# Another place in the sequence for the four groups that TensorE gathers, and another semaphore for VectorE

**Profiler page.** The page is one execution under the profiler, slowest core; times in us unless marked ns, Lnnn a source line. Parts: engine busy times, 40 slices in busy tenths (PEclk is TensorE's granted clock), DMA queues, the critical chain, the costliest instruction groups (busy, mean ns, idle before and its releaser), DMA issues.

```text
span 984.0 us, 22052 instructions
## 1 busy us (share of the span) xinstructions
PE 754.1 (77%) x4750; PEld 604.3 (61%) x4822; DVE 661.5 (67%) x1590; ACT 368.2 (37%) x648; POOL 718.2 (73%) x762
## 2 busy tenths in 40 slices
PE   1744697667338888888777889988898898887888
PEld 1704572222137777777676778877786787776684
DVE  8577878878835555545577767877677777666555
ACT  3743596766413333333344433222222222222230
POOL 6777777777777777777777777777777777777750
PEclk9856795655669999999999999999999999999899
DMA  9576532333543333333444333232333233323223
GB/s 297 130 272 173 128 73 73 81 80 79 138 98 74 74 76 74 72 78 74 100 93 103 89 85 73 63 77 64 64 66 77 63 67 73 67 65 67 57 53 99
DMA packets 102661, 91.31 MB, mean 93 GB/s; under 512 B 73637, under 2 KB 78389, under 8 KB 102408
## 3 DMA queue, kind: packets, MB, share of 16 engines
q1 hardware_dynamic: 76144, 51.04, 19.6%
q0 software_dynamic: 24256, 37.31, 17.6%
q10 hardware_dynamic: 2136, 1.62, 0.6%
HBM read 72.00 MB, written 14.54 MB: 88 GB/s over the span
## 4 chain that ended last, share of the span: by engine, by line
PE 43%; issue 15%; POOL 11%; SPq 7%; DMA 7%; ACT 6%; DVE 5%; ACTq 4%; another core or an unknown queue 1%; DVEq 0%; POOLq 0%
PE pd L1002 17%; PE pc L985 13%; POOL ring L642 11%; DMA ring<-p_table,src_idx 3%; SPq L538 3%; PE pb L1015 3%; PE pc L877 3%; ACT r_sb L799 2%; ACTq L824 2%; PE pa L965 2%; PE pa L919 2%; DMA big_a<-zeros 2%; DMA xs<-x_stack 2%; SPq L524 2%; ACT r_sb L761 1%
## 5 line engine op out<-in xcount | busy, mean ns | idle before, releaser
L642 POOL DMA_INDIRECT ring<-p_table,src_idx x710 | 672.3, 947 | 216.6 <-issue 199.8
L1002 PE MATMUL pd<-hm 128*97 128x193 f32 x1564 | 387.6, 330 | 0.0
L985 PE MATMUL pc<-w3q,r_sb 128*128 128x96 f32 x1564 | 290.4, 269 | 87.8 <-ACT r_sb L799 42.4
L985 PEld LDWEIGHTS pc<-w3q,r_sb 128*128 128x128 f32 x1564 | 273.6, 193 | 127.4 <-issue 61.1
L799 ACT ACTIVATE r_sb<-pa 128x512 f32<-128x512 f32 x196 | 116.7, 596 | 445.7 <-PE pa L965 238.2
L1301 DVE TENSOR_TENSOR pc<-pc,ring 128x384 f32<-128x384 f32 x194 | 109.4, 564 | 209.1 <-PE pc L985 158.4
L1002 PEld LDWEIGHTS pd<-hm 128*97 128x97 f32 x1564 | 199.0, 167 | 0.3
L1204 DVE BATCH_NORM_STATS2 edge_st<-r_sb 96x512 f32 (+1 forms) x196 | 121.4, 675 | 36.2 <-ACT r_sb L761 34.8
L1015 PE MATMUL pb<-ring 128*128 128x288 bf16 x784 | 112.1, 294 | 15.7 <-DVE ring L1355 14.2
L1355 DVE TENSOR_TENSOR ring<-ring,pb 128x896 bf16<-128x896 f32 x112 | 117.0, 1079 | 0.0
L1280 DVE TENSOR_TENSOR hm<-hot_n,pb 128x384 f32<-128x384 f32 x196 | 106.9, 546 | 0.0
(11 more groups left out here) (125 smaller groups left out, 476.1 us busy)
## 6 DMA issues: line engine op xcount, KB each, us to landing
w3q<-q_table SPq DMA_DIRECT2D x782, 11.2 KB
ring<-p_table,src_idx POOLq DMA_INDIRECT x710
ln_buf<-p_table ACTq DMA_DIRECT2D x704, 0.4 KB
xs<-x_stack SPq DMA_DIRECT2D x98, 72.0 KB
x_stack<-ring SPq DMA_DIRECT2D x6, 980.0 KB
xs<-x_stack SPq DMA_DIRECT2D x98, 60.0 KB
ln_buf<-p_table SPq DMA_DIRECT2D x320, 0.4 KB
ring<-in_x_nodes SPq DMA_DIRECT2D x5, 480.0 KB, 9.0
```

Source lines behind the costliest of these rows:

```text
L642: nc.gpsimd.indirect_dma_start(out=ring[:, tile * C:(tile + 1) * C], out_offset=None, in_=table, in_offset=bass.IndirectOffsetOnAxis(ap=id ...
L985: last = nc.tensor.matmul(pc[:, j % 2, t * C:(t + 1) * C], r_sb[:, j % 2, t * TILE:(t + 1) * TILE], w3q[:, j, t, :], start=True, stop=True)
L1002: last = nc.tensor.matmul(pd[0:M1, j % 2, 0:HW], hm[:, j, t, WIN:HW], hm[:, j, t, :], start=(t == 0), stop=(t == n - 1))
```

**Old kernel.**

| | us |
|---|---|
| median of 3 runs | 984.2 (983.63 to 984.53) |
| the profiled execution, its time | 985.79 |
| the profiled execution, its span in the trace | 984.0 |
| busy in the span: TensorE / VectorE / ScalarE / GpSimd | 754.1 / 661.5 / 368.2 / 718.2 |
| GpSimd's gathers from the table, 710 of 947 ns | 672.3 |

**Reference program.**

```python
def _mlp(h, W, b, gamma, beta):
    h = jax.nn.relu(h @ W + b)
    mu = jnp.mean(h, axis=0)
    var = jnp.mean(jnp.square(h - mu), axis=0)
    return gamma * (h - mu) * jax.lax.rsqrt(var + EPS) + beta

h = jnp.maximum(_layernorm(x, axis=-1), 0.0)
node_feat = _mlp(h, W_node, b_node, g_node, beta_node)
edge_feat = _mlp(edge_attr, W_edge, b_edge, g_edge, beta_edge)
row, col = src, dst
message = jnp.concatenate([h[row], h[col], edge_feat], axis=1)
message = _mlp(message, W_msg, b_msg, g_msg, beta_msg)
agg = jax.ops.segment_sum(message, col, num_segments=6250)
out = x + agg + node_feat
```

**Change tried.** The NEAR groups are 130, 150, 170 and 187 in place of 186 to 189; the schedule in which TensorE builds their rows (groups 106 to 185) stays. GpSimd's list of groups changes with that. GpSimd no longer waits for each gather three groups later to count it up in `gathered`; VectorE waits on the four semaphores that the gathers themselves raise, and GpSimd waits, ahead of a gather, for the one four places earlier in its list.

```diff
-AHEAD = 3
-NEAR = tuple(range(FAR[0] - 4, FAR[0]))
+NEAR = (130, 150, 170, 187)
...
-            pool.sem_inc(gathered, RAW)
...
                 by_pool = pool_groups()
-                for n in range(len(by_pool) + AHEAD):
-                    if n < len(by_pool):
-                        g = by_pool[n]
-                        if g == node_slot:
-
-                            pool.wait_ge(q_stored, 16 * NQ)
-                        if g == splits_slot:
-
-                            pool.wait_ge(stack_stored, 16 * len(STACK))
-                        wait(pool, pre_added, slot_freed(g))
-                        gather(g, p_table, gather_done[n % 4])
-                    m = n - AHEAD
-                    if m >= 0:
-                        pool.wait_ge(gather_done[m % 4], 64 * (m // 4) + 16 * tiles(0, by_pool[m]))
-                        pool.sem_inc(gathered, 1)
+                for n, g in enumerate(by_pool):
+                    if g == node_slot:
+
+                        pool.wait_ge(q_stored, 16 * NQ)
+                    if g == splits_slot:
+
+                        pool.wait_ge(stack_stored, 16 * len(STACK))
+                    wait(pool, pre_added, slot_freed(g))
+                    if n >= 4:
+
+                        pool.wait_ge(gather_done[n % 4], 64 * (n // 4))
+                    gather(g, p_table, gather_done[n % 4])
...
                     if g in NEAR:
-                        dve.wait_ge(near_made, (g - NEAR[0] + 1) * TPG)
-                        rows = near[:, (g - NEAR[0]) * (TPG * C):(g - NEAR[0] + 1) * (TPG * C)]
+                        k = NEAR.index(g)
+                        dve.wait_ge(near_made, (k + 1) * TPG)
+                        rows = near[:, k * (TPG * C):(k + 1) * (TPG * C)]
...
                     else:
-                        dve.wait_ge(gathered, g + 1 - far_before(g))
+                        if g >= RAW:
+                            m = g - RAW - far_before(g)
+                            dve.wait_ge(gather_done[m % 4], 64 * (m // 4) + 16 * tiles(0, g))
...
-        "src_near": src[NEAR[0] * GROUP:(NEAR[-1] + 1) * GROUP].reshape(len(NEAR), GROUP),
+        "src_near": _np.stack([src[g * GROUP:(g + 1) * GROUP] for g in NEAR]),
```

More of the change, by code:

```diff
@@ L253, in graph_layer @@
         gather_done = [sem(f"gather_done{k}") for k in range(4)]
-        gathered = sem("gathered")
         far_in = [sem(f"far_in{k}") for k in range(len(FAR))]
```

**Predicted.** GpSimd's gathers were taken to set the pace from about 735 us to the end. An earlier last add (6.3 us) plus TensorE's smaller backlog (2 us) made about 8 us, giving 976.2 us, between 973.8 and 981.5.

**Effect.** Change in run time: -0.5%.

| | before | after |
|---|---|---|
| median of 20 runs, us | 984.2 | 979.48 |
| lowest to highest, us | 983.63 to 986.28 | 975.34 to 985.18 |
| runs below 977 us / above 982 us | 0 / 20 | 6 / 5 |
| profiled execution: time / span, us | 985.79 / 984.0 | 976.5 / 974.7 |

The ratio after to before is 0.995, with a 95% interval of 0.9934 to 0.9967: faster by 0.5%, 4.7 us. The spread of these runs has grown from 2.7 to 9.8 us. The profiled execution after is one of the quick ones, so its trace tells where the time goes when all goes well; the profiled execution before lies 1.6 us above its median.

What follows compares the result with a forecast made beforehand.

Steps and rivals of the forecast that it cites:

- From about 735 us on the gathers set the pace of the old kernel, and the places decide: Loop from about 735 us to the end: GpSimd's gathers set the pace, adds wait 22.2 us; places matter more.
- The semaphores are worth about 0.1 us: VectorE's waits for gathers: exchanging the counter on GpSimd's queue for the gathers' own semaphores is worth about 0.1 us.
- The last add comes at about 954.8 and the last sum 2 to 3 us behind it: End of loop: last add at about 954.8 instead of 961.10 gives 6.3 us; last sum's lag falls from 5.04 us.
- VectorE and TensorE then do their backlog while GpSimd goes on: From group 185, whose rows come 15 us sooner at about 922: backlog done during GpSimd's remaining gathers; about 8 us altogether.
- The range of 973.8 to 981.5 us: Whole kernel: 976.2 us predicted, between 973.8 and 981.5; faster by over 0.2% 0.88, within 0.2% 0.05.
- The strongest way to the other side, TensorE at its lower clock in the output matmuls, with 986.5 us: Six output matmul pairs of 1.72 us take twice that, 10.3 us more, end near 986.5; slower by over 0.2% 0.07.

**Why the prediction was right in its direction and too large in its gain.**

The change takes 4.7 us from the median, 984.2 to 979.48 us, because the four groups that TensorE gathers no longer stand together at 186 to 189, behind the last group for which the loop had to wait. It takes no more, because the end then hangs on how soon the loop itself gets to group 185: at 922.73 us in a run of 976.5 us, at 930.63 in one of 982.56 (the new places with the old counter). On the way there its pace is that of SyncE's issue of row loads, which is shown between groups 110 and 140, where the loop went from 3.95 to 3.54 us for a group once some of these loads were left out.

- **From about 735 us on the gathers set the pace of the old kernel, and the places decide.** The places do: with the new places and the old counter the kernel took 978.05 us, with the old places and the new semaphores 984.1 us, and the 22.2 us that the adds waited for the counter between 735 and 938 us are gone. But 735 us is 115 us too early. The first add of that stretch that waited for a gather is that of group 167, and from 140 to 166 the old loop took (842.20 - 734.16) / 26 = 4.16 us for a group at its own pace, much as the new one (4.20 us). Groups 166 and 167 in VectorE's timeline before:

```profile
842.20 0.57 DVE L1301 TENSOR_TENSOR pc<-pc,ring 128x384 f32<-128x384 f32 x1 [1.68 <-issue]
849.54 0.57 DVE L1301 TENSOR_TENSOR pc<-pc,ring 128x384 f32<-128x384 f32 x1 [3.41 <-POOLq L671]
```

- **The semaphores are worth about 0.1 us.** Right as far as it can be measured: 1.0002 (0.9986 to 1.0018) for them alone. In GpSimd's program the count for group 185 stands behind the gathers of group 194, the last of which ran from 949.71 us on; the add still started at 937.25, 0.13 us after the last landing. So the queue was that far ahead of the gathers, and the counter followed the landing at once.
- **The last add comes at about 954.8 and the last sum 2 to 3 us behind it.** Right in the quick run that was profiled: 954.38, and 2.43 us behind. 961.10 - 954.38 = 6.72 us and 5.04 - 2.43 = 2.61 us make up the whole 9.3 us between the two profiled spans, 984.0 and 974.7. In the late run they were 957.85 and 5.03 us.
- **"VectorE and TensorE then do their backlog while GpSimd goes on."** This is the step that was mis-sized: about 8 us were forecast for the median, 4.7 us came; only a quick run, at 976.5 us, comes near the 976.2 that were forecast. It took for granted that the loop is at group 185 by the time its rows are there, and gave the loop's own pace no term. The rows are there at 918.60 + 2.41 = 921.01 us, as forecast (about 922). The loop is there at 922.73 in a quick run, 1.7 us behind them, so there is nothing to spare at that group; a late run with the same places added it at 930.63. That the two nearly meet in a quick run is luck, since the forecast worked out only one of them. From there the late loop needs 27.2 us for the ten groups left (930.63 to 957.85), and the last gather lands at about 954.3, so the loop must be at 185 by about 927. Each microsecond later than that is lost, and up to 2.6 us more with it, since the clock-keeping matmuls (1.67 us of matmuls whose results nobody reads) then stand in the way again. The trace of before could have shown it: 19 more groups at 4.16 us from 842.20 give an estimate of 921 us for group 185 without any wait for gathers. And its SyncE issued almost without a pause, with 1.7 us of waits in all from 735 to 925 us, 0.6 of them for TensorE; in the change it has none there. A view of SyncE's queue after (start us, us):

```profile
780.43 1.92 SPq L594 DMA_DIRECT2D w3q<-q_table  x4
782.53 0.64 SPq L536 DMA_DIRECT2D ln_buf<-p_table  x2
783.36 1.86 SPq L594 DMA_DIRECT2D w3q<-q_table  x4
785.40 1.52 SPq L536 DMA_DIRECT2D ln_buf<-p_table  x2
786.98 0.31 SPq L578 DMA_DIRECT2D xs<-x_stack  x1
788.27 2.04 SPq L594 DMA_DIRECT2D w3q<-q_table  x4
```

  The loads of `w3q` are the four row loads of each group, those of `ln_buf` the single-row loads for groups 190 and 191. Two groups take 788.27 - 780.43 = 7.8 us, and the only larger gap, 1.0 us behind the load of `xs`, is where SyncE reads the next addresses into registers. With 167 of the single-row loads left out the loop took 3.54 us for a group in place of 3.95 between groups 110 and 140, ran into the gathers, and all four runs came in at 975.6 to 978.4 us. With 484 loads left out of ScalarE's queue it took 3.96 us, and three runs of ten were above 986 us. So in that stretch it is SyncE's issue and not the number of DMAs. From 140 to 185 no run separates the two, since the gathers held the relieved loop there; that SyncE sets the pace is inferred from its queue without waits. The Trainium skill, DMA: Bandwidth & Descriptors, section Issuing engines are not separate DMA queues, says that starting DMAs from several engines saves only sequencer time, which is usually small beside the DMA. That starting a DMA costs sequencer time agrees with these runs; here that time, 0.3 to 0.5 us from one load to the next, was what the loop waited for.
- **The range of 973.8 to 981.5 us.** It held the median, but 6 of the 20 runs lie above it. The spread was taken for that of the old kernel, whose 20 runs are within 2.7 us (of 42 further runs three took 988 to 990 us and the others 982.7 to 986.5). That is the second thing the old trace hid: waits for the gathers swallow what the loop loses earlier. With the loop started 10.8 us later the old kernel took 1.2 us more (ratio 1.0018, 0.9995 to 1.0041), while the changed one went from 979.48 to 994.07 us (from 0.995 to 1.0083 of the old kernel). Against the quick run, the late run with the new places lost 3.4 us up to the loop's first add, 3.4 more in the first 60 groups, 1.1 up to group 100 and 0.1 from there to 185.
- **The strongest way to the other side, TensorE at its lower clock in the output matmuls, with 986.5 us.** It did not come: each pair took 1.72 us as before. Late runs of the change do reach 985 us, but the late run that was profiled, 982.56 us, owes it to the loop; its pairs took 1.72 us too.

What stays open: why runs differ by several microseconds in the start of the loop and its first groups. The granted clock is between 0.5 and 0.9 in the page's slices before the loop, and in the loop's first stretch (287 to 330 us) it was 0.85 in the late run against 0.89 in the quick one, but no run isolates it. Only one late run with the new places and no added delay was profiled, so that the runs at 985 us have the same cause is inferred from it and from the delayed kernels.

**What to carry to other kernels.**

Rows that an engine had made ready ahead of time were worth more here where the queue that sets the pace was about to fall behind than at the very end, where the work on them had to follow that queue's last wait: spread such work so that both end together. When a change moves a wait out of the way, look ahead for the next queue that has no pauses, DMA issue too, and size the gain by that queue's time for one group. Look also for where the wait begins, not only for its sum. A kernel with very even times may be hiding uneven stages behind one steady wait; once that wait goes the spread shows, and the median moves by less than the best run.

**What was not expected of the hardware.**

TensorE's clock fell within the loop after a short pause, but not after every pause of that length. In the change TensorE stood idle for 2.59 us ahead of 931.60, while SyncE issued eight row loads in 4.66 us, ran at half speed for the stretch that followed, and was back at full speed behind it. Ahead of 867.87 it had been idle for the same 2.59 us and went on at full speed. Busy time of PE, PEld, DVE, ACT and POOL, then the granted clock, the busy share of the DMA engines and GB/s, in four stretches of the kernel after:

```profile
867.87:870.87 3.00, 3.00 (x23) 2.69 (x23) 2.14 (x5) 0.41 (x1) 2.25 (x3) 1.00 0.29 54
925.00:931.50 6.50, 4.01 (x29) 3.48 (x28) 3.16 (x9) 1.96 (x4) 4.98 (x6) 1.00 0.36 75
931.60:935.00 3.40, 3.40 (x14) 3.30 (x14) 0.00 (x0) 0.00 (x0) 2.49 (x4) 0.50 0.32 72
935.00:940.00 5.00, 4.95 (x38) 4.81 (x38) 2.97 (x9) 1.96 (x4) 3.78 (x5) 1.00 0.33 68
```

From 925 us on the granted clock is 1.00, 0.50 and 1.00 (2.4, 1.2 and 2.4 GHz), and a pair of matmuls into `pd` took 0.85 us in the middle stretch and 0.49 us on either side. What makes the difference between the two pauses no run here shows. The add of group 188 waited 5.21 us behind the pause and the slower matmuls together. It cost nothing in this run, since the loop still reached group 194 ahead of its gather.
